# Embedding transposes two tiles behind, a bias moved to ScalarE, and routing steps packed two to a shared block

## The chip, the core and the metric

The kernel runs on one core of a Trainium2 chip as one program. TensorE (PE) multiplies matrices into PSUM, VectorE (DVE) and ScalarE (ACT) compute on PSUM and SBUF, GpSimd (POOL) works on SBUF and issues some transfers, SyncE (SP) issues most of the others. Each engine runs its own queue in order, and they wait for each other through semaphores. The metric is the device time in microseconds.

## The reference

```python
h = patches(x) @ W_proj.T + b_proj                  # 64 images x 36 tokens = 2304 tokens, 768 -> 192
h = h + attention(layernorm(h))
h = h + ffn(layernorm(h))

def attention(x):                                   # per image: 36 tokens, 12 heads of 64
    q, k, v = (heads(x @ W) for W in (Wq, Wk, Wv))
    q, k = elu(q) + 1, elu(k) + 1
    for i in range(3):                              # pairs of tokens: 36, 18, 9, 5 (padded)
        k, v = pair_mean(k), pair_mean(v)
        k = gelu(ln(k @ pool_W[i] + pool_b[i]) * pool_g[i] + pool_be[i])
    k = k / sqrt(tokens left)
    out = q @ (k.T @ v) / (q . sum(k) + 1e-6)
    for i in (2, 1, 0):
        out = gelu(ln(out @ exp_W[i] + exp_b[i]) * exp_g[i] + exp_be[i])
    return out @ Wo + bo

def ffn(x):                                         # expert: silu(min(x@W1, 10)) * clip(x@W3, +-10) @ W2
    scores = sqrt(softplus(x @ gate_w))
    top 2 of scores + gate_bias; weights = scores of the two / their sum
    return shared_expert(x) + sum over the two of weight * expert(x)   # 8 experts, hidden 768
```

## The kernel before

Tokens stand in 18 tiles of 128, or 6 chunks of 384; heads in 6 pairs, and two pairs are a couple, so the key map has 18 couples t (`ALL`). Matrices for PE are float16 in two parts, a high part and the low rest. The order on every engine is written out by hand, and a wait names a semaphore and a count; nothing is scheduled by a planner.

**Embedding** (the loop over `TILES` on each engine). PE makes tile t in PSUM bank t % 2 (`embed`, L918), waiting for `emb_read`. VectorE adds the bias into `resid` (L1752), takes the statistics (L1754, L1756); ScalarE makes the reciprocal deviation with Ln and Exp (`norm1`, L1344, L1346); VectorE writes the normalised row `x1row` (L1763), two buffers. PE turns it (`turn_x1`, three transposes, L927, bank 2 + t % 2), ScalarE copies the high parts of the turned tile into `x16` (L1352, L1355) and VectorE writes the low parts (`tokens_low`, L1738, L1739). PE's order is embed(t+1), turn(t). At tiles 6 and 8 ScalarE also makes the high parts of the key and query weights (L1361), at tiles 8, 10, 12 and 14 VectorE their low parts (`weights_low`, L1746). From some 31 us on GpSimd splits expert weights into parts beside all this (L824, L826, L828), loaded and stored by SyncE.

**Key stage** (the loop over t in `range(ALL)`). PE projects couple t (`project`, L946) into banks 4 to 7, waiting for the map of t-2; ScalarE takes exp (L1367), VectorE finishes the map (`finish_map`, L1769) and adds neighbouring tokens (`pool_couple`, L1775). Every second chunk of couples completes three first pooled maps m: PE multiplies with the centred weights (`kf_pe`, L402) in one bank pair, ScalarE squares for the variance (`ksq_act`, L428), VectorE adds the bias (`ky_dve`, L434), and PE sums the squares (`ks_pe`, L420). Product m+1 needs bank and so the bias of m (`late = 0`). VectorE also centres the weights of the maps in four pieces (`prepare`, L1796 to L1809) at t = 0 to 3, and reduces rows for the values at t = 7, 9, 11 (`pooled_rows`, L1782, L1784). Then come the two parts of the reciprocal deviation (`r_part`, L350, L352), a table load for Gelu (L1391), and the pooled stages.

**Shared expert and routing.** 36 blocks k (6 chunks by 6 hidden blocks). PE: `shared_gate_up(k)` (L1202, ten products), sometimes a transpose, `shared_down(k-2)` (L1214, nine). VectorE for block k: the clipped up part (L2012), the low part of block k-1 (`shared_low`, L2005), the product (L2025), and after it `routing(k)`, one piece of the choice of experts: `best` twice, weight sums, weights, copy of the prefix products of PE, five scan steps, places, tile counts, tile ends, slots of the first and of the second choice, expert table. In block `PREFIX_AT` PE makes the prefix products (L1173, L1174). When the slots are known (`slots_ready`) GpSimd scatters the 36 tile rows to their places in `slots` (L883), SyncE then loads row tiles (`load_row`), and PE turns the first in the last shared block and goes on to the 43 routed tiles (L1234 their gate and up products).

## Time and profile before

| | |
|---|---|
| median of 3 runs | 878.51 us (876.51 to 881.27) |
| the profiled execution | 878.35 us, its span 876.6 us |
| PE busy | 738.1 us (84%) |
| DVE busy | 659.7 us (75%) |
| ACT busy | 434.7 us (50%) |
| POOL busy | 424.2 us (48%) |
| chain that ended last | PE 58%, DVE 20%, issue 7%, ACT 7%, POOL 4%, DMA 3% |

The times below are microseconds from the start of the span. Busy time of an engine is the sum of its instructions; the chain of work that ended last is followed back from the last instruction, each time to what released it. The stages on this clock: embedding to 73, keys to 137, pooled stages to 199, queries to 231, core to 300, expansions to about 490, norm and routing scores to 516, shared expert to 614, routed tiles to the end.

### The profile page before, as it was taken

Reading aid. Unit: us, or ns where it says so; the run is one execution under the profiler, and the core shown is the slowest. Engines: PE = TensorE matmul, PEld = TensorE weight load, DVE = VectorE, ACT = ScalarE, POOL = GpSimd, SP = SyncE. Lnnn points to the kernel's source line nnn. Section 1 sums busy time; section 2 is a strip of 40 time slices with the busy share of each in tenths; the row PEclk is TensorE's granted clock in tenths of the full one; section 3 lists DMA queues with packets and bytes.
Section 4 is the critical chain, followed back from the end, with each engine's and each line's share of the span. In section 5 each row is a group of like instructions: output and inputs, shape, how many; then the busy total and the mean of one; then the engine's idle time right before and its main releaser. Section 6 shows DMA issues by size and latency. Waiting matters only on the chain.

```text
span 876.6 us, 18718 instructions
## 1 busy us (share of the span) xinstructions
PE 738.1 (84%) x5630; PEld 466.2 (53%) x5630; DVE 659.7 (75%) x1364; ACT 434.7 (50%) x795; POOL 424.2 (48%) x469
## 2 busy tenths in 40 slices
PE   5876787669899967678688787998899999999994
PEld 5764233235577611111377665676566666666663
DVE  3788888774576679678567568866499999999994
ACT  1433345645334467857633553454255555555552
POOL 7599989871022598787730000277033333333332
PEclk9999998858999979879699659999699999999998
DMA  9644344430100044344493750022722222222221
GB/s 338 234 129 139 118 134 134 127 119 1 64 3 1 2 127 129 116 135 125 126 363 77 305 243 1 24 69 73 206 37 37 37 37 37 37 37 37 36 27 18
DMA packets 64568, 88.56 MB, mean 101 GB/s; under 512 B 12688, under 2 KB 50752, under 8 KB 63344
## 3 DMA queue, kind: packets, MB, share of 16 engines
q1 hardware_dynamic: 53744, 69.66, 24.7%
q0 software_dynamic: 9488, 14.73, 8.6%
q10 hardware_dynamic: 1264, 3.17, 0.9%
q8 instruction: 50, 0.82, 0.4%
q14 instruction: 22, 0.18, 0.1%
HBM read 54.23 MB, written 33.31 MB: 100 GB/s over the span
## 4 chain that ended last, share of the span: by engine, by line
PE 58%; DVE 20%; issue 7%; ACT 7%; POOL 4%; DMA 3%; DVEq 0%; ACTq 0%; SPq 0%; POOLq 0%
PE psum L1234 16%; PE psum L1253 7%; PE psum L946 5%; POOL slots L883 4%; PE psum L1243 3%; DVE arena_b L557 3%; PE psum L533 2%; PE psum L522 2%; PE psum L1142 2%; PE psum L918 2%; PE psum L1039 2%; PE psum L509 2%; PE psum L1086 1%; PE psum L1051 1%; DVE arena_b L1769 1%
## 5 line engine op out<-in xcount | busy, mean ns | idle before, releaser
L1234 PE MATMUL psum<-arena,xT 128*128 x645 | 162.7, 383 | 0.1
L903 POOL DMA_INDIRECT out<-orow,dest x43 | 77.2, 1795 | 162.5 <-DVE orow L2054 159.8
L1538 ACT ACTIVATE arena_b<-psum 128x256 f32<-128x256 f32 x129 | 49.6, 384 | 116.0 <-PE psum L1234 116.0
L2044 DVE SCALAR_TENSOR_TENSOR arena_b<-arena_b 128x256 f16<-128x256 f32 (+1 forms) x258 | 97.8, 421 | 9.7
L824 POOL TENSOR_TENSOR hidT<-stage,scale 128x512 f16<-128x512 f32 (+1 forms) x81 | 82.6, 1020 | 32.1 <-DMA stage<-in_w 27.0
L828 POOL TENSOR_TENSOR stage<-stage,hidT 128x512 f16<-128x512 f32 (+1 forms) x81 | 91.1, 1125 | 6.3
L1234 PEld LDWEIGHTS psum<-arena,xT 128*128 128x128 f16 x645 | 61.6, 99 | 47.3 <-issue 2.4
L1253 PE MATMUL psum<-arena,hidT 128*128 x774 | 85.3, 246 | 0.8 <-DVE orow L2054 0.5
L826 POOL TENSOR_TENSOR stage<-stage,scale 128x512 f32<-128x512 f32 (+1 forms) x81 | 82.7, 1022 | 6.3
L541 ACT ACTIVATE arena_b<-arena_b,vecs 128x768 f32<-128x768 f32 x54 | 55.5, 1027 | 59.8 <-DVE arena_b L557 59.8
L1543 ACT ACTIVATE hidT<-psum 128x512 f16<-128x512 f16 x129 | 76.8, 595 | 1.3 <-PE psum L1243 1.2
L557 DVE TENSOR_TENSOR arena_b<-arena,psum 128x768 f32<-128x768 f32 x54 | 51.4, 951 | 30.7 <-PE psum L509 29.5
L946 PE MATMUL psum<-arena 128*128 128x384 f16 (+1 forms) x360 | 65.0, 338 | 8.3 <-DVE arena_b L1769 8.3
L1202 PE MATMUL psum<-stage,arena 128*128 128x384 f16 x360 | 67.0, 335 | 0.6 <-ACT stage L1501 0.6
L2037 DVE TENSOR_SCALAR arena_b<-psum 128x256 f32<-128x256 f32 x129 | 54.6, 423 | 12.9 <-ACT arena_b L1538 11.5
L1253 PEld LDWEIGHTS psum<-arena,hidT 128*128 128x128 f16 x774 | 62.3, 98 | 1.5 <-issue 1.2
L2047 DVE TENSOR_TENSOR arena_b<-arena_b 128x256 f16<-128x256 f32 x129 | 54.8, 425 | 4.4
L946 PEld LDWEIGHTS psum<-arena 128*128 128x128 f16 (+1 forms) x360 | 35.0, 100 | 39.6 <-issue 9.6
L1367 ACT ACTIVATE arena_b<-psum,log_scale_minus 128x768 f32<-128x768 f32 x36 | 32.4, 901 | 40.3 <-PE psum L946 40.2
L1243 PE MATMUL psum<-ident,arena_b 128*128 128x128 f16 x516 | 49.9, 219 | 0.1
L522 PE MATMUL psum<-arena_b,arena 64*64 64x384 f32 x288 | 35.5, 565 | 16.8 <-DVE arena L563 14.2
L1243 PEld LDWEIGHTS psum<-ident,arena_b 128*128 128x128 f16 x516 | 37.8, 98 | 20.6 <-DVE arena_b L2047 0.3
(244 smaller groups left out, 1443.0 us busy)
## 6 DMA issues: line engine op xcount, KB each, us to landing
stage<-in_w SPq DMA_DIRECT2D x54, 256.0 KB, 2.9
arena<-parts SPq DMA_DIRECT2D x8, 1536.0 KB, 13.9
arena<-in_patches SPq DMA_DIRECT2D x18, 384.0 KB, 8.7
parts<-hidT SPq DMA_DIRECT2D x54, 128.0 KB, 2.4
parts<-stage SPq DMA_DIRECT2D x54, 128.0 KB, 2.4
stage<-in_w SPq DMA_DIRECT2D x27, 192.0 KB, 2.4
arena<-parts SPq DMA_DIRECT2D x8, 576.0 KB, 20.7
xrow<-slots SPq DMA_DIRECT2D x43, 96.0 KB, 1.9
```

Of the source, the lines that this page charges most:

```text
L557: dve.tensor_tensor(zb2[:, b, :, :], q_y[:, p:p + 2, c * CHUNK:(c + 1) * CHUNK], psum[:, 0:2, 0:CHUNK], ALU.mult).then_inc(G.z_out, 1)
L824: pool.tensor_tensor(values[0:rows, b, 0:n], src, scale, ALU.mult).then_inc(split, 1)
L826: pool.tensor_tensor(src, src, scale, ALU.mult).then_inc(split, 1)
L828: pool.tensor_tensor(rests[0:rows, b, 0:n], src, values[0:rows, b, 0:n], ALU.subtract).then_inc(split, 1)
L903: pool.indirect_dma_start(out[:, :], bass.IndirectOffsetOnAxis(dest[:, m, 0:1], 0), orow[:, m % 2, :], None, compute_op=ALU.add).then_inc( ...
L946: mm = pe.matmul(bank[at + a][:, 0:CHUNK], w[0:rows, part, p * 128:(p + 1) * 128], x16[0:rows, x, c * CHUNK:(c + 1) * CHUNK], start=(x, pa ...
L1202: mm = pe.matmul(bank[2 * (k % 2) + to][:, 0:CHUNK], w13_all[:, at:at + 128], xS[:, c % 2, x, :], start=(x, half, w) == (0, 0, 0), stop=(h ...
L1234: mm = pe.matmul(bank[u][:, :], xT16[:, b, k, :], w13_all[:, ds(e * 2 * W13 + w * W13 + h * 2 * HIDDEN + u * 512, 512)], start=(k, h, w) = ...
L1243: mm = pe.transpose(bank16[3 + u][:, k * 128:(k + 1) * 128], hsplit[:, u, k // 2, (k % 2) * 128:(k % 2 + 1) * 128], ident16[:, :])
L1253: mm = pe.matmul(bank[6][:, 0:DIM], hidT[:, u, 2 * x + j, :], w2_all[:, ds(e * 2 * W2 + w * W2 + (2 * u + j) * DIM, DIM)], start=(u == 0 a ...
L1543: act.activation(hidT[:, u, :, :], bank16[3 + u][:, 0:512].rearrange("p (k t) -> p k t", k=4), ACT.Copy).then_inc(hidT_out, 1)
L2044: dve.scalar_tensor_tensor(out=dst, in0=sgate[:, u, :], scalar=SILU_LIMIT, in1=sup[:, u, :], op0=ALU.min, op1=ALU.mult).then_inc(hid_parts, 1)
```

## The change

- PE: `turn_x1` of tile t-2 follows `embed` of tile t (before: t-1). ScalarE copies the high parts of t-2 ahead of `norm1(t)` (`tokens_high`), VectorE makes the low parts of t-2 and waits for the transposes of t-2 before it writes the buffer of `x1row`.
- The first three pieces of `prepare` run in tiles 0, 1 and 2 of the embedding, the fourth after the first couple of the key stage.
- The bias of the nine first pooled maps is an Identity activation on ScalarE (`ky_act`), right after the Square of the same map; `kz_dve` of stage 0 waits for it.
- Routing pieces: two in blocks 1, 2, 4, 5, 6, 7 and one in block 8, the prefix products of PE in block 3 (before: one a block, with the prefix products in block 5, to block 14).

```diff
-        PREFIX_AT = 5
+        PREFIX_AT = 3
+        LATE = 5
+        ROUTING = {1: (1, 2), 2: (3, 4), 4: (6, 7), 5: (8, 9), 6: (10, 11), 7: (12, 13), 8: (14,)}
...
+        def ky_act(act, m):
+            c, j = divmod(m, COUPLES)
+            P, n, at = ks[0], F_CHUNK[0], map_bank(0, m)
+            act.activation(KBUF[0][:, 2 * j:2 * j + 2, c * n:c * n + n], psum[:, at:at + 2, 0:n], ACT.Identity,
+                           bias=bias_of(0)).then_inc(P.y_out, 1)
...
         def kz_dve(dve, i, q):
+            if i == 0:
+                dve.wait_ge(P.y_out, q + 1)
...
             embed(0, 0)
+            embed(0, 1)
             pe.wait_ge(consts_set, 3)
-            for it in range(TILES // 2 - 1):
-                embed(it, 1)
-                turn_x1(it, 0)
-                embed(it + 1, 0)
-                turn_x1(it, 1)
-            embed(TILES // 2 - 1, 1)
+            for t in range(2, TILES):
+                embed(*divmod(t, 2))
+                turn_x1(*divmod(t - 2, 2))
             turn_x1(TILES // 2 - 1, 0)
...
-            for t in range(TILES):
+            def tokens_high(t):
                 b, cols = t % 2, slice(t * TILE, (t + 1) * TILE)
-                norm1(t, b)
...
+            for t in range(TILES):
+                if t >= 2:
+                    tokens_high(t - 2)
+                norm1(t, t % 2)
...
+            tokens_high(TILES - 2)
+            tokens_high(TILES - 1)
...
                     ksq_act(act, 0, m)
+                    ky_act(act, m)
...
-                if t:
-                    tokens_low(t - 1)
+                if t >= 2:
+                    tokens_low(t - 2)
+                    dve.wait_ge(x1T_ps, t - 1)
+                if t < 3:
+                    prepare(t)
                 if t in LOW_AT:
                     weights_low(LOW_AT.index(t))
...
-            tokens_low(TILES - 1)
+            tokens_low(TILES - 2)
+            tokens_low(TILES - 1)
...
             for t in range(ALL + 1):
-                if t >= 4:
-                    pooled_y(t - 4)
...
-                prepare(t)
+                if t == 0:
+                    prepare(3)
...
-                if k:
-                    routing(k)
+                for piece in ROUTING.get(k, ()):
+                    routing(piece)
```

VectorE at the third embedding tile; its bias is `resid<-psum,bproj`, its normalised row `arena<-resid,mv,rs`. Before:

```order
L1752 TENSOR_TENSOR resid<-psum,bproj 128x192
L1754 BN_STATS stats<-resid 128x6
L1756 BN_AGGR mv<-stats 128x2
L1738 TENSOR_TENSOR arena<-psum,arena 128x128
L1739 TENSOR_TENSOR arena<-psum,arena 64x128
L1763 TENSOR_SCALAR arena<-resid,mv,rs 128x192
```

Now:

```order
L1794 TENSOR_TENSOR resid<-psum,bproj 128x192
L1796 BN_STATS stats<-resid 128x6
L1798 BN_AGGR mv<-stats 128x2
L1753 TENSOR_TENSOR arena<-psum,arena 128x128
L1754 TENSOR_TENSOR arena<-psum,arena 64x128
L1766 TENSOR_TENSOR arena<-arena,wmean 64x6x64
L1808 TENSOR_SCALAR arena<-resid,mv,rs 128x192
```

The place of the low parts is the same, but they belong to tile 0 where they belonged to tile 1, and a piece of `prepare` (L1766) stands ahead of the normalised row.

ScalarE in the key stage, at the first three pooled maps: exponentials of the key map (768 columns), Square into `arena_b`. Before:

```order
L1367 ACTIVATE arena_b<-psum,log_scale_minus 128x768 x7
L428 ACTIVATE arena_b<-psum,bcen 128x768
L1367 ACTIVATE arena_b<-psum,log_scale_minus 128x768
L428 ACTIVATE arena_b<-psum,bcen 128x768
L1367 ACTIVATE arena_b<-psum,log_scale_minus 128x768
L428 ACTIVATE arena_b<-psum,bcen 128x768
```

Now:

```order
L1381 ACTIVATE arena_b<-psum,log_scale_minus 128x768 x7
L430 ACTIVATE arena_b<-psum,bcen 128x768
L442 ACTIVATE arena<-psum,bcen 128x2x384
L1381 ACTIVATE arena_b<-psum,log_scale_minus 128x768
L430 ACTIVATE arena_b<-psum,bcen 128x768
L442 ACTIVATE arena<-psum,bcen 128x2x384
L1381 ACTIVATE arena_b<-psum,log_scale_minus 128x768
L430 ACTIVATE arena_b<-psum,bcen 128x768
L442 ACTIVATE arena<-psum,bcen 128x2x384
```

Each Square is followed by the bias of the same map (L442), with no table load between.

VectorE in shared block 7: up part, low part, shared result of the first chunk, product, and the routing behind it. Before:

```order
L2012 TENSOR_SCALAR arena_b<-psum 128x384
L2005 TENSOR_TENSOR hidT<-arena_b,hidT 128x384
L1997 SCALAR_TENSOR_TENSOR resid<-psum,resid 128x576
L2025 SCALAR_TENSOR_TENSOR arena_b<-arena_b 128x384
L1647 COPY arena_b<-arena_b 128x16
L1648 TENSOR_TENSOR arena_b<-arena_b 128x128
L1647 COPY arena_b<-arena_b 128x32
L1648 TENSOR_TENSOR arena_b<-arena_b 128x112
```

Now:

```order
L2006 SCALAR_TENSOR_TENSOR resid<-psum,resid 128x576
L2034 SCALAR_TENSOR_TENSOR arena_b<-arena_b 128x384
L1683 TENSOR_TENSOR ecount<-ecount 128x8
L1684 TENSOR_SCALAR ecount<-ecount 128x8
L1685 TENSOR_TENSOR arena_b<-arena_b,ecount 128x144
L1689 TENSOR_TENSOR arena_b<-arena_b 128x144
L1690 TENSOR_REDUCE small<-arena_b 128x18
L1691 CAST slot<-small 128x18
L1689 TENSOR_TENSOR arena_b<-arena_b 128x144
L1690 TENSOR_REDUCE small<-arena_b 128x18
L1691 CAST slot<-small 128x18
```

Where two scan steps stood, the slots of both choices are written, so the last of them is ready in block 7, not in block 13.

## Rows read from the trace of the kernel before

**Rows 1.** stage windows: us, then busy (count) of PE, PEld, DVE, ACT, POOL; clock, DMA, GB/s

```profile
13.10:73.50 60.40, 47.20 (x268) 41.44 (x268) 43.65 (x112) 24.31 (x75) 46.22 (x57) 0.94 0.60 209
73.50:137.00 63.50, 44.93 (x275) 18.36 (x273) 56.34 (x64) 26.33 (x31) 56.32 (x53) 0.97 0.42 129
...
612.40:622.20 9.80, 4.76 (x22) 2.63 (x23) 2.43 (x6) 1.40 (x3) 0.59 (x1) 0.57 0.86 186
```

**Rows 2.** timeline, embedding, one undisturbed tile: start, length, engine, line, names, idle before

```profile
26.37 0.55 PE L927 MATMUL psum<-ident,arena 128*128 128x128 f32 x3
...
26.75 2.12 PE L918 MATMUL psum<-arena_b,arena 128*128 128x192 f32 x12
...
28.43 0.38 DVE L1763 TENSOR_SCALAR arena<-resid,mv,rs 128x192 f32<-128x192 f32 x1
28.86 0.28 PEld L927 LDWEIGHTS psum<-ident,arena 128*128 128x128 f32 x3 [0.29 <-DVE arena L1763]
```

**Rows 3.** groups by line, VectorE, 13.1 to 73.5 us: busy, mean ns, idle before

```profile
L1763 DVE TENSOR_SCALAR arena<-resid,mv,rs 128x192 f32<-128x192 f32 x18 | 12.0, 669 | 3.3 <-ACT rs L1346 3.0
...
L1752 DVE TENSOR_TENSOR resid<-psum,bproj 128x192 f32<-128x192 f32 x18 | 6.4, 357 | 10.6 <-DMA gatew<-in_gatew 8.2 <-PE psum L918 1.6
...
L1738 DVE TENSOR_TENSOR arena<-psum,arena 128x128 f16<-128x128 f32 x18 | 5.3, 292 | 9.0 <-ACT arena L1355 9.0
L1746 DVE SCALAR_TENSOR_TENSOR arena<-arena 128x768 f16<-128x768 f32 (+1 forms) x4 | 5.2, 1308 | 0.1
```

**Rows 4.** timeline, scatter of the rows and start of the routed tiles

```profile
561.20 0.21 POOL L880 COPY arena_b<-small 128x18 f32<-128x18 f32 x1 [75.15 <-DVE slot L1676]
...
610.50 0.96 POOL L883 DMA_INDIRECT slots<-arena_b,slot  x1 [0.30 <-issue]
...
615.05 0.48 PE L1181 MATMUL psum<-ident,xrow 128*128 128x128 f16 x3 [3.92 <-DMA xrow<-slots]
...
628.51 0.81 PE L1234 MATMUL psum<-arena,xT 128*128 x3
```

**Rows 5.** groups by line, 73.5 to 137 us, key stage

```profile
L1769 DVE SCALAR_TENSOR_TENSOR arena_b<-arena_b,psum 128x768 f32<-128x768 f32 x18 | 17.1, 948 | 5.0 <-ACT arena_b L1367 4.9
...
L1775 DVE TENSOR_TENSOR arena<-arena_b 128x384 f32<-128x384 f32 x18 | 15.5, 860 | 0.6
...
L434 DVE TENSOR_SCALAR arena<-psum,bcen 128x768 f32<-128x768 f32 x9 | 9.1, 1008 | 1.1 <-ACT arena_b L428 1.1
...
L428 ACT ACTIVATE arena_b<-psum,bcen 128x768 f32<-128x768 f32 x9 | 8.1, 901 | 8.6 <-PE psum L402 8.5
...
L1782 DVE TENSOR_REDUCE arena_b<-arena 128x256 f32<-128x2048 f16 x3 | 6.8, 2271 | 0.0
...
L1788 DVE TENSOR_TENSOR arena<-arena,wmean 64x384 f32<-64x384 f32 x2 | 1.9, 974 | 0.1
```

**Rows 6.** line L1763 alone: shortest, median, longest ns

```profile
L1763 DVE TENSOR_SCALAR arena<-resid,mv,rs x18: 379/381/1242, 14.7 to 70.1; 128x192 f32<-128x192 f32 x18
```

**Rows 7.** timeline, key stage, two key products

```profile
118.69 1.80 PE L946 MATMUL psum<-arena 128*128 128x384 f16 x10
...
122.00 1.80 PE L946 MATMUL psum<-arena 128*128 128x384 f16 x10
```

**Rows 8.** timeline, GpSimd, end of the first weight split

```profile
201.28 0.62 POOL L845 COPY arena<-arena 64x120 f32<-64x120 f32 x2 [7.11 <-ACT arena L472]
```

**Rows 9.** timeline, shared expert, blocks 2, 3, 34 and 35

```profile
526.49 0.56 DVE L2012 TENSOR_SCALAR arena_b<-psum 128x384 f32<-128x384 f32 x1
...
530.21 0.56 DVE L2012 TENSOR_SCALAR arena_b<-psum 128x384 f32<-128x384 f32 x1
...
606.98 1.79 PE L1202 MATMUL psum<-stage,arena 128*128 128x384 f16 x10
...
609.35 1.79 PE L1202 MATMUL psum<-stage,arena 128*128 128x384 f16 x10
```

**Rows 10.** timeline, embedding, a slow embedding product

```profile
40.56 3.69 PE L918 MATMUL psum<-arena_b,arena 128*128 128x192 f32 x12
```

More of the change, by code:

```diff
@@ L1811, in prepare @@
                     dve.wait_ge(prep, PREP)
-            def pooled_y(t):
-                m = pooled_couple(t)
-                if m is not None:
-                    ky_dve(dve, 0, m)
+            for t in range(TILES):
+                b = t % 2
+                dve.wait_ge(embedded, t + 1)
+                dve.tensor_tensor(resid[:, t, :], bank[b][:, 0:DIM], bproj[:, :], ALU.add).then_inc(emb_read, 1)
+                dve.wait_ge(emb_read, t + 3)
+                dve.bn_stats(stats[:, b, :], resid[:, t, :]).then_inc(ln1_dve, 1)
+                dve.wait_ge(ln1_dve, t + 1)
+                dve.bn_aggr(mv1[:, b, :], stats[:, b, :]).then_inc(ln1_stat, 1)
+                if t >= 2:
[3 more added lines that the diff above has]
+                    prepare(t)
+                if t in LOW_AT:
+                    weights_low(LOW_AT.index(t))
+                dve.wait_ge(ln1_act, t * 2 + 2)
+                dve.wait_ge(ln1_stat, t + 1)
+                dve.tensor_scalar(x1row[:, b, :], resid[:, t, :], mv1[:, b, 0:1], rs1[:, b:b + 1],
+                                  ALU.subtract, ALU.mult).then_inc(x1_ready, 1)
@@ new lines, in _, with finish_map, pool_couple @@
+            tokens_low(TILES - 2)
+            tokens_low(TILES - 1)
+            def finish_map(S, dst, at, t):
+                dve.wait_ge(S[1], t + 1)
+                dve.scalar_tensor_tensor(out=dst, in0=kg[:, t % 2, :, :], scalar=SCALE, in1=psum[:, at:at + 2, 0:CHUNK],
+                                         op0=ALU.min, op1=ALU.max).then_inc(S[3], 1)
+            def pool_couple(t):
+                c, j = divmod(t, COUPLES)
+                dve.wait_ge(k_f[3], t + 1)
+                dve.tensor_tensor(kp1[:, 2 * j:2 * j + 2, c * (CHUNK // 2):(c + 1) * (CHUNK // 2)], kg[:, t % 2, :, 0::2],
+                                  kg[:, t % 2, :, 1::2], ALU.add).then_inc(k_f[4], 1)
@@ new lines, in _, with pooled_rows @@
+            xv = x16.rearrange("p h (i t) -> p h i t", t=TOKENS_PER_IMAGE)
+            def pooled_rows(h):
+                images = slice(h * IMAGES, (h + 1) * IMAGES)
+                dve.tensor_reduce(xp[:, images, 0:4], xv[:, h, :, 0:32].rearrange("p i (r t) -> p i r t", t=8),
+                                  AX.X, ALU.add).then_inc(xp_out, 1)
+                dve.tensor_reduce(xp[:, images, 4:5], xv[:, h, :, 32:36].unsqueeze(2), AX.X,
+                                  ALU.add).then_inc(xp_out, 1)
@@ L1829, in _ @@
                     pool_couple(t)
-                if t == ALL:
-                    pooled_y(ALL - 3)
-                prepare(t)
+                if t == 0:
+                    prepare(3)
                 if t in (7, 9, 11):
@@ L1836, in _ @@
             r_cols(dve, 0, 1, 0, CHUNK)
-            pooled_y(ALL - 2)
             kvar_dve(dve, 0, 2)
             kz_dve(dve, 0, 0)
-            pooled_y(ALL - 1)
             kz_dve(dve, 0, 1)
```

48 lines of the change are left out of this document (9 added, 39 removed).

## The prediction

> **What bounds the kernel now.** I read the stage windows first, then the timeline and the groups by line of the stages that the diff touches, then the chain of waits around the scatter. Everything between these stages (pooled maps, queries, attention core, expansions) keeps its instructions and waits on what the stages ahead hand over, so a microsecond saved ahead of it should arrive at the end.
>
> Embedding, 13.1 to 73.5 us: 18 tiles in 60.4 us [rows 1]. No engine is full: PE is busy 47.2 us of it, VectorE 43.65. An undisturbed tile takes 28.86 - 26.37 = 2.49 us: embedding products 2.12, then PE waits 0.29 for x1row (L1763) before the three transposes [rows 2]. Eighteen such tiles would be 45 us; the rest is tiles disturbed by a weights' split (L1746) or by L1763 itself. Of VectorE's idle time 9.0 us is the wait of `tokens_low` for ScalarE's hi parts (L1355), 3.0 for the row's rstd, 1.6 for PE [rows 3]. The loop is a ring through all three engines, and a delay on one is passed on to the others because only one tile lies between embedding and transpose.
>
> Key stage, 73.5 to 137 us: VectorE is busy 56.34 of 63.5 us [rows 1]. It is the bound.
>
> End of the shared expert: PE idles 3.92 us for the first routed rows and works at a granted clock of 0.57, that is mostly at 1.2 of 2.4 GHz, until tile 1 starts at 628.51. These rows hang on 36 scatters of GpSimd that start when the slots are known, at 561.20 [rows 1, 4].
>
> **Part 1, the embedding loop.** PE now turns tile t-2 after embedding t, ScalarE copies the hi parts of t-2 ahead of norm 1 of t, VectorE makes the low parts of t-2. The order of one tile on ScalarE is as before (two copies, Ln, Exp), and turn(t-2) still stands right behind embed(t), so the copies start no earlier within a tile; what is new is that x1row(t) has a whole further tile to be late in. PE needs 2.49 - 0.29 = 2.2 us a tile. VectorE needs six instructions: 0.36 + 0.36 + 0.18 + 0.29 + 0.29 + 0.38 plus some 0.04 each between, 2.1 us, undisturbed. So in the disturbed part VectorE sets the pace alone, and I count on its line: the wait of 9.0 goes except for the last tile, whose copies still follow its transposes directly (1.5 stays): -7.5. The 1.6 for PE goes. Of the 3.0 for rstd I take half, since ScalarE's two weight copies (1.47 each) still stand ahead of the next tile's work: -1.5. Added are the first three pieces of `prepare`, which leave the key stage. There they cost 0.94, 1.01 and twice 0.97 [rows 5], L1788; in tiles 0 to 2 GpSimd does not yet split weights, and one L1788 took 0.55 where it met nothing: +2.6. Sum -8.0. The wait of `x1row` for its buffer (x1T_ps, t-1) is new on VectorE; behind it stand L1763 and all of the next tile. It costs nothing, because `tokens_low(t-2)`, ahead of it in the same queue, already waits for ScalarE, which waited for the same transposes.
>
> Bounds: L1763 took 379 ns at best, 1242 at worst, 669 in the mean [rows 3, 6]; the long ones ended together with an instruction of GpSimd. Eleven tiles stay beside the split, which starts at 31 us. At 1242 each they cost 11 x 0.863 = 9.5 us of lengthening against 18 x 0.29 = 5.2 now: 4.3 worse. At best the embedding gains 10.
> The Trainium skill (SBUF — State Buffer, "SBUF: two separate sides") calls the port pair of VectorE and GpSimd an exclusive lock held for a whole instruction. By that rule a busier VectorE meets GpSimd more often; I give it as a rival below, with its price from the rows above.
>
> **Part 2, the key stage.** `ky` of the first pooled maps (L434, 9 x 1.008 = 9.1 us) leaves VectorE, with 1.1 us of wait ahead of it, for ScalarE, where the like Square on the same PSUM pair takes 901 ns (L428): 8.1 us there, beside 26.3 busy of 63.5 [rows 1, 5]. No table load is added in the order of ScalarE. `prepare` takes 3.9 us away. VectorE's load falls to 43 us, and then others limit, so I don't take all 14:
> - products 0 to 6: product t needs map t-2. Five maps (0.95), four poolings (0.86) and the last piece of `prepare` (1.6) give 9.8 us; before it was 15.1.
> - products 6 to 9 carry key maps and sums: PE's pitch is 122.00 - 118.69 = 3.31 [rows 7], 9.9 us in all; VectorE would need 8.3. ScalarE has exp, Square and bias, 2.7 of the 3.3, and the bias of m ends ahead of key map m+1, which needs the bank.
> - products 9 to 12 wait for VectorE, with two reductions L1782 (2.27 each, 2.7 with their small one) between: 8.2. Products 12 to 15, a reduction and a burst again: 10.1. To the first key map of the tail 6.2.
> - the tail (last three couples, two parts of r, table load): 10.1 for 9.3 before, since three biases of 0.9 now stand on ScalarE between Squares and r. Where the change loses, it is here: +0.8.
> The sum is 54.3 us, with 1 us for poolings that meet GpSimd 55.3, against 63.6 now (first map at 73.56 to the table load at 137.15): -8.3. Bounds: -5 if VectorE's poolings all take their longest, -10 if PE's clock is never lowered.
>
> Whether the 16.3 us survive: GpSimd ends the first split at 194.2 us by its own pace, and its next work waited 7.11 us for ScalarE until 201.28 [rows 8]. That work would be ready at 185, is done at 197, and PE asks for it after the queries, now at 231, then at 215. Eighteen microseconds of slack, so nothing is lost.
>
> **Part 3, the routing.** A steady shared block takes PE 609.35 - 606.98 = 2.37 us; VectorE's own three instructions take 1.41. With one piece of routing the VectorE block of `best` took 530.21 - 526.49 = 3.72 [rows 9]; a piece is 2.31 (`best`), 1.35, 1.14, 1.2, 1.04, 0.95, 0.87, 0.86, 1.17, 1.63, 0.87 us. I laid both engines out block by block from 522.57: VectorE 6.2 us for block 1, then 3.9, 1.4, 3.7, 3.2, 3.4 and, with the shared result, 4.6 for block 7. The slots are ready at 549.0 rather than 561.1, 12 us sooner. PE, which needs the low part of block k-1 for its down product, falls behind: block 10 starts at 550.7 rather than 547.6, and after block 15 it is 2.9 us late, since the old order still had pieces there.
> The scatter takes 610.50 + 0.96 - 561.20 = 50.3 us [rows 4] and ends near 599.5, the rows land by 603; PE ends the shared blocks at 614.0. So the scatter is off the path and PE's own work is what ends last: turn, first tile with warm clock, and tile 1 starts at 620.9 rather than 628.51: -7.6. The two last weight transfers of GpSimd (8.3 us for 1.5 MB) start at 614 and run beside the load of row block 2, which is needed at 622; it lands by then or a microsecond late. Bounds: -4 if PE falls 6 us behind, -9.
>
> **Sum.** The profiled execution took 878.35 us, its span is 876.6; the median of the three runs is 878.51. 878.35 - 8.0 - 8.3 - 7.6 = 854.4.
>
> **Rivals.**
> - Port: VectorE collides with GpSimd more than now. Embedding +4.3 as above, keys +3.7: 862. For it speaks that every long L1763 ended with an instruction of GpSimd; against it that L1763 is as long as GpSimd's rest at any phase, and 0.669 is already such a mean.
> - Stacked pieces: PE starves longer in blocks 1 to 8, or the first routed rows wait for something else (a transfer in the same queues), and part 3 brings nothing: 878.35 - 16.3 = 862. Against it: every wait in my layout is shorter than the 10 us that the scatter has to spare.
> - Better than laid out, with PE's clock at 2.4 GHz through both early stages, where one embedding took 3.69 us rather than 2.12 [rows 10]: 848.
> - The early gain is lost before the core, on GpSimd's split: 878.35 - 7.6 = 870.7. Against it the slack above.
> - Slower than before: the engine that now waits in small steps for VectorE is PE, and its clock stays at 1.2 GHz. Embedding product 3.69 for 2.12 makes the disturbed tiles 4.3 instead of 3.1 us, ten of them +12; the doubled key products add 2.7 in nine and 1.7 in nine more couples, +39. All of it would be +51; the change loses from about half of that on. At six tenths: 854.4 + 30.6 = 885. Against it: these stages had 0.94 and 0.97 granted, with longer waits than I expect [rows 1].
> The Trainium skill (TensorE: Matmul & The Clock Gate, "What's actually happening") says that throttled is the default and activity releases it; by that rule the shorter waits should lift the clock, not lower it.
>
> **Chances.** Forecast as laid out (849 to 860) 0.65; port 0.14; part 3 brings nothing 0.07; better 0.07; early gain lost 0.03; slower 0.04. The range 846 to 866 holds the first four with most of their own spread. A measurement of this kernel tells some 0.5% (4.4 us) from no change: faster by more than that 0.94, within it 0.02, slower 0.04.
>
> **What would show it.** Embedding: undisturbed pitch near 2.2, the wait of L1738's successor for ScalarE down from 9.0 to about 2, last low part near 65. Keys: no bias on VectorE, PE pitch 3.3 in the bursts, Gelu table load near 121. Routing: first scatter near 533 (16.3 earlier by the stages ahead, 12 by the pieces), no wait of PE for the first routed rows, clock near 1 at tile 0. It is wrong if the table load stays past 128, or if PE waits over 3 us for anything at the first routed tile.

## The result, and the profile after

| | |
|---|---|
| median before, 10 runs | 879.31 us (872.31 to 885.03) |
| median after, 10 runs | 849.75 us (844.62 to 854.38) |
| ratio, with its 95% interval | 0.9666 (0.962 to 0.9711) |
| profiled execution before, after | 878.35 us, 850.0 us |
| span before, after | 876.6 us, 848.1 us |

The forecast was 854.4 us with a range of 846 to 866; the profiled execution gained 28.35 us where 23.9 were forecast. The sum is compared with the spans here, 876.6 - 848.1 = 28.5.

The stage windows come first, with columns as in [rows 1]. The kernel after:

```profile
12.30:60.10 47.80, 42.15 (x268) 38.72 (x268) 42.21 (x116) 24.31 (x75) 34.23 (x47) 1.00 0.63 227
60.10:114.80 54.70, 45.11 (x275) 18.48 (x273) 45.23 (x51) 33.22 (x41) 48.02 (x44) 0.97 0.41 126
114.80:173.70 58.90, 39.93 (x226) 19.19 (x226) 43.74 (x66) 35.22 (x49) 49.27 (x48) 0.77 0.41 125
...
204.90:410.40 205.50, 164.23 (x1501) 72.78 (x1501) 144.96 (x167) 121.30 (x151) 133.46 (x164) 0.87 0.29 87
...
592.20:599.90 7.70, 5.99 (x52) 3.99 (x50) 5.05 (x11) 2.54 (x6) 1.16 (x2) 1.00 0.69 233
```

The same view of the kernel before, for the three stages that [rows 1] doesn't have (pooled stages; core and the expansions up to the first product of the output projection; end of the shared expert to the second routed tile):

```profile
137.15:199.30 62.15, 42.16 (x226) 20.32 (x226) 46.08 (x66) 35.08 (x49) 50.48 (x49) 0.74 0.40 123
...
231.20:432.60 201.40, 160.27 (x1500) 70.73 (x1500) 145.21 (x166) 121.50 (x151) 132.38 (x163) 0.89 0.29 88
...
611.10:628.50 17.40, 11.10 (x53) 6.65 (x53) 5.30 (x12) 2.78 (x7) 1.68 (x4) 0.61 0.82 205
```

The embedding is 12.5 us shorter and its granted clock rose from 0.94 to 1.00, with PE busy 42 us instead of 47 for the same 268 products. The key stage lost 9 us, with VectorE busy 45.2 of 54.7 us instead of 56.3 of 63.5. The pooled stages gained 3.2 us, and core with expansions lost 4.1, with the same instructions, and their clocks moved the same way, from 0.74 to 0.77 and from 0.89 to 0.87. The last row is the end of the shared expert: 7.7 us at full clock where 17.4 us at 0.61 stood.

For all kernels of this study I cut the program at six instructions that each of them has: VectorE's first resid, its first key map, the Gelu table load, PE's first and last gate and up products of the shared expert, and the gate product that the prediction calls the start of tile 1. Each number is the difference of two starts in the timeline, in us. "Middle" holds pooled stages, queries, core, expansions and scores. The last column runs to the end of the span.

| kernel | first resid at | embedding | keys | middle | shared | turn | routed |
|---|---|---|---|---|---|---|---|
| before | 13.13 | 60.43 | 63.59 | 378.81 | 93.39 | 19.16 | 248.1 |
| after | 12.29 | 47.92 | 54.56 | 379.28 | 96.35 | 9.54 | 248.2 |
| embedding and prepare alone | 13.41 | 48.98 | 60.95 | 376.94 | 95.06 | 18.56 | 248.5 |
| embedding alone | 13.36 | 47.36 | 66.76 | 376.51 | 94.77 | 16.44 | 249.2 |
| bias alone | 13.25 | 60.63 | 56.99 | 381.50 | 94.67 | 17.16 | 249.5 |
| routing alone | 12.45 | 59.88 | 64.35 | 379.57 | 96.50 | 9.53 | 248.3 |
| before, GpSimd's split late | 13.31 | 52.44 | 67.14 | 381.24 | 93.38 | 18.71 | 248.3 |
| after, GpSimd's split late | 12.42 | 42.70 | 52.52 | 400.33 | 96.34 | 9.54 | 248.0 |
| after, looser routing | 13.31 | 48.97 | 55.50 | 376.09 | 92.51 | 9.53 | 256.0 |
| after once more | 13.12 | 47.54 | 54.69 | 375.98 | 96.34 | 9.53 | 248.1 |
| after, stores ahead | 13.20 | 48.45 | 53.27 | 378.87 | 96.33 | 9.54 | 248.0 |
| after, looser routing, stores ahead | 12.33 | 47.92 | 54.47 | 372.54 | 92.50 | 9.53 | 248.6 |

After against before: 0.84 (start) + 12.51 + 9.03 - 0.47 - 2.96 + 9.62 - 0.07 = 28.5. The table also tells what is chance. The start varies by 1.1 us and the middle, whose instructions are the same in all twelve, from 372.5 to 381.5 (the after with a late split left out), at a mean granted clock of 0.84 to 0.87. So the 0.84 us at the start is no gain of the change, and a difference below some 5 us is read from the stage, not from the medians.

The stages that the change does touch vary as well. With the split early, the embedding is 59.9 to 60.6 us in the three kernels with the old loop and 47.5 to 49.0 in the six with the new loop and the pieces of `prepare`: a gain of 10.9 to 13.1. The key stage of the kernel before is the shortest of the four with bias and `prepare` on VectorE (63.6 to 67.1), so the 9.0 us are at the low end. Shared and turn together are 111.2 to 113.6 us in the five kernels with the old routing and 105.9 to 106.0 in the five with the packed one: 5.2 to 7.8.

VectorE in the embedding, by line (columns as in [rows 3], which it answers to), the kernel after:

```profile
L1808 DVE TENSOR_SCALAR arena<-resid,mv,rs 128x192 f32<-128x192 f32 x18 | 10.5, 582 | 1.6 <-issue 1.4 <-PE psum L937 0.2
...
L1794 DVE TENSOR_TENSOR resid<-psum,bproj 128x192 f32<-128x192 f32 x18 | 6.4, 356 | 7.8 <-DMA gatew<-in_gatew 7.3
L1761 DVE SCALAR_TENSOR_TENSOR arena<-arena 128x768 f16<-128x768 f32 (+1 forms) x4 | 5.4, 1346 | 0.1
...
L1753 DVE TENSOR_TENSOR arena<-psum,arena 128x128 f16<-128x128 f32 x18 | 4.7, 263 | 1.5 <-ACT arena L1362 1.5
...
L1766 DVE TENSOR_TENSOR arena<-arena,wmean 64x384 f32<-64x384 f32 x2 | 1.1, 550 | 0.0
L1774 DVE TENSOR_REDUCE wsum<-arena 128x6 f32<-128x768 f32 x1 | 0.9, 919 | 0.0
L1777 DVE TENSOR_SCALAR wmean<-wsum 128x6 f32<-128x6 f32 x1 | 0.2, 234 | 0.0
```

The low parts waited 9.0 us for ScalarE before and 1.5 now. The waits of 3.0 for ScalarE's rstd (the reciprocal deviation) and of 1.6 for PE's embeddings are gone; ahead of L1808 stand 1.4 us of "issue", 0.15 us in each of nine tiles. The pieces of `prepare` have come in with 0.9 + 0.2 + 1.1. The 7.3 us on a DMA lie before the first resid.

PE in the timeline, kernel after: three embeddings where nothing disturbs them, then the two transposes that a weights' low part delayed. It answers to [rows 2].

```profile
19.70 2.12 PE L928 MATMUL psum<-arena_b,arena 128*128 128x192 f32 x12
21.66 0.49 PE L937 MATMUL psum<-ident,arena 128*128 128x128 f32 x3
21.98 2.12 PE L928 MATMUL psum<-arena_b,arena 128*128 128x192 f32 x12
...
24.26 2.12 PE L928 MATMUL psum<-arena_b,arena 128*128 128x192 f32 x12
...
38.77 0.55 PE L937 MATMUL psum<-ident,arena 128*128 128x128 f32 x3 [0.99 <-DVE arena L1808]
...
45.19 0.55 PE L937 MATMUL psum<-ident,arena 128*128 128x128 f32 x3 [1.39 <-DVE arena L1808]
```

The pitch is 2.28 us and PE waits for nothing; it was 2.49 with 0.29 of wait. An undisturbed embedding tile now costs PE 2.28, VectorE about 2.1. PE waits for x1row in four tiles only, those in which VectorE has a weights' piece (1.35 in the mean) to do, for 1 to 1.4 us; in the kernel before it waited in ten, 14.3 us in all for 5.2 now.

The scatter and the start of the routed tiles, kernel after, timeline, answering to [rows 4]:

```profile
527.56 0.21 POOL L890 COPY arena_b<-small 128x18 f32<-128x18 f32 x1 [63.37 <-DVE slot L1691]
...
575.92 0.96 POOL L893 DMA_INDIRECT slots<-arena_b,slot  x1 [0.31 <-issue]
...
592.03 0.33 PE L1189 MATMUL psum<-ident,xrow 128*128 128x128 f16 x3
592.20 0.91 PE L1222 MATMUL psum<-arena,hidT 128*128 128x192 f16 x9
594.82 1.25 PE L1242 MATMUL psum<-arena,xT 128*128 x5 [1.71 <-ACT xT L1546]
...
599.94 1.24 PE L1242 MATMUL psum<-arena,xT 128*128 x5
```

The last scatter ends at 576.9, 15 us before PE turns the first routed rows. The 3.92 us of wait are gone, what is left is 1.71 for ScalarE's copy of the turned rows, and the first gate product (five matmuls) takes 1.25 us instead of the 2.31 that it took behind the wait.

The chain that ended last is now PE 61%, DVE 13%, ACT 4%, issue 4%, GpSimd and DMA 0%; DVE had 20% and GpSimd 4%.

### The profile page after: what moved, and what is told of

Same layout as the page of the kernel before. It is cut to its first block, busy times and chain, and to the rows that moved or that the text cites. A ratio compares the mean times of both kernels' runs of the same rounds, so it can differ in the third digit from the quotient of the medians.

```text
span 848.1 us, 18724 instructions
## 1 busy us (share of the span) xinstructions
PE 731.4 (86%) x5630; PEld 463.4 (55%) x5630; DVE 643.8 (76%) x1355; ACT 441.6 (52%) x804; POOL 423.2 (50%) x469
## 4 chain that ended last, share of the span: by engine, by line
PE 61%; DVE 13%; ACT 4%; issue 4%; DVEq 0%; DMA 0%; POOL 0%; POOLq 0%; ACTq 0%
PE psum L1242 16%; PE psum L1261 7%; PE psum L1210 5%; PE psum L954 4%; PE psum L1251 3%; PE psum L532 3%; DVE arena_b L567 3%; PE psum L543 2%; PE psum L1222 2%; PE psum L1150 2%; PE psum L1047 2%; PE psum L519 2%; PE psum L1094 2%; PE psum L1059 2%; ACT arena_b L551 1%
## 5 line engine op out<-in xcount | busy, mean ns | idle before, releaser
L1242 PE MATMUL psum<-arena,xT 128*128 x645 | 160.3, 379 | 1.7 <-ACT xT L1546 1.7
L834 POOL TENSOR_TENSOR hidT<-stage,scale 128x512 f16<-128x512 f32 (+1 forms) x81 | 81.8, 1010 | 38.4 <-DMA stage<-in_w 34.1
L532 PE MATMUL psum<-arena_b,arena 64*64 64x384 f32 x288 | 36.1, 574 | 17.5 <-DVE arena L573 14.3
## 6 DMA issues: line engine op xcount, KB each, us to landing
stage<-in_w SPq DMA_DIRECT2D x54, 256.0 KB, 2.9
```

Source lines behind the costliest of these rows:

```text
L834: pool.tensor_tensor(values[0:rows, b, 0:n], src, scale, ALU.mult).then_inc(split, 1)
L1242: mm = pe.matmul(bank[u][:, :], xT16[:, b, k, :], w13_all[:, ds(e * 2 * W13 + w * W13 + h * 2 * HIDDEN + u * 512, 512)], start=(k, h, w) = ...
```

## The experiments

**Embedding and prepare alone.** The full change with two of its parts taken back:

```diff
-        PREFIX_AT = 3
+        PREFIX_AT = 5
-        ROUTING = {1: (1, 2), 2: (3, 4), 4: (6, 7), 5: (8, 9), 6: (10, 11), 7: (12, 13), 8: (14,)}
+        ROUTING = {1: (1,), 2: (2,), 3: (3,), 4: (4,), 6: (6,), 7: (7,), 8: (8,), 9: (9,), ..., 14: (14,)}
...
-                    ky_act(act, m)
...
+                if t >= 4:
+                    pooled_y(t - 4)
```

> The kernel before with the new embedding loop (transposes two tiles behind, hi parts a tile late, first three pieces of prepare in tiles 0 to 2); bias of the first pooled maps and routing as before. Theory, after the trace of the changed kernel: the loop itself is worth what its stage window shows, -12.6 us, and the key stage, still bound by VectorE, gives back the 3.9 us of prepare, so -16 us, ratio 0.982. Rival (the sizes that I forecast): -8.0 - 3.9 = -12, ratio 0.986, and the rest of the embedding's gain needs nothing but another run's luck. A second rival: the early gain meets a wait of the core or of the weights' split and under 6 us arrive.

Measured: 863.76 us, ratio 0.9797 (0.9754 to 0.9839). Embedding 48.98 and keys 60.95 us: -11.45 and -2.64, together -14.1 in the profile. The theory's 16 lies between this and the medians' 17.6; the forecast's sizing of the embedding (-8.0) is too small. All of the gain arrived at the shared expert (it starts at 500.28 for 515.96 us), so nothing was lost on the way.

**Embedding alone.** As above, and prepare back in the key stage:

```diff
-                if t < 3:
-                    prepare(t)
...
-                if t == 0:
-                    prepare(3)
+                prepare(t)
```

> As the run before, but all of prepare stays in the key stage. Theory: in tiles 0 to 2 the three pieces (2.25 us) lie on VectorE's line, which sets the pace there, so the embedding stage is 2 us shorter than with them, about 45.5 us, and the key stage stays at 63.6 as before: -14.5 us in all, 1.5 us slower than with the move. Rival: the first tiles have a reserve in which prepare is free; then the embedding is 47.8 us in both and this kernel is 3.5 to 4 us slower than the one with the move.

Measured: 868.74 us, ratio 0.9873 (0.9823 to 0.9922). The embedding without the pieces is 47.36 us, 1.6 shorter than with them (2.25 us of instructions). That looks like the theory, by which they lie on VectorE's line, but the tiles say otherwise: counted from the first resid, the ninth tile's stands at 16.54 us without the pieces and at 17.04 with them. So they cost 0.5 us. In the first two tiles VectorE waits 0.60 us each for rstd without them, and with them it doesn't. The other 1.1 us come later, with the split: the 18 normalised rows lose 3.5 us to it here and 4.8 in the run before. The rival, a reserve in the first tiles, is nearer. Both stages took longer than expected: 47.36 us for 45.5, and 66.76 for 63.6 in the key stage, at a granted clock of 0.95 for 0.97. So the profile gained 12.2 us and not 14.5. Between the two profiles, moving `prepare` is worth 5.8 - 1.6 = 4.2 us, part of which is chance.

**Bias alone.** The kernel before, with `ky_act` and its wait in `kz_dve` as in the change, and no other part of it.

```diff
                     ksq_act(act, 0, m)
+                    ky_act(act, m)
...
-                if t >= 4:
-                    pooled_y(t - 4)
```

> The kernel before with the bias of the nine first pooled maps on ScalarE alone; embedding, prepare and routing as before. Theory: VectorE bounds the key stage with 56.5 of 63.7 us, loses 9 x 1.008 us and keeps the rest, so the stage falls to about 57 us, -6.5, ratio 0.9925. Rival: with the bias gone PE and ScalarE limit at once (pitch 3.31 in the bursts), the stage falls by 3 us only, ratio 0.997. A third: ScalarE's nine biases of 0.9 us delay exp and nothing is gained.

Measured: 871.11 us, ratio 0.9868 (0.9825 to 0.9911). The key stage is 56.99 us, -6.6: the theory. In ScalarE's groups for that stage the bias follows its Square with no idle time, and VectorE waits less for ScalarE's exp than before (3.5 us for 4.9 in [rows 5]):

```profile
L430 ACT ACTIVATE arena_b<-psum,bcen 128x768 f32<-128x768 f32 x9 | 8.1, 899 | 0.5 <-PE psum L404 0.3
L442 ACT ACTIVATE arena<-psum,bcen 128x768 f32<-128x768 f32 x9 | 8.1, 895 | 0.0
```

The stage ran at a granted clock of 1.00 where the kernel before had 0.97, and PE was busy 1.6 us less (43.46 for 45.02), so up to that much of the 6.6 may be clock. Against it, VectorE's poolings took longer, 906 ns in the mean for 860. The medians say more than the profile (-10.2 for spans of -2.9, since the middle of this execution was the longest of all but the after with a late split); the stage is what I go by.

**Routing alone.** The kernel before with `PREFIX_AT = 3` and the packed table `ROUTING` of the change.

```diff
-        PREFIX_AT = 5
+        PREFIX_AT = 3
...
-                if k:
-                    routing(k)
+                for piece in ROUTING.get(k, ()):
+                    routing(piece)
```

> The kernel before with the packed routing pieces alone. Theory: the shared stage is 3 us longer (PE behind VectorE in its first ten blocks), the stretch from its end to the second routed tile falls from 17.4 to 7.7 us, since rows are there and PE's clock stays up: -6.7 us, ratio 0.9924. Rival: what ends last there also hangs on the split's last transfers or on the transfers in the same queues, which all come 22 us earlier in the full change; alone, the packing brings 3 us or less.

Measured: 872.36 us, ratio 0.99 (0.9864 to 0.9936). Shared 96.50 (+3.1), turn 9.53 (-9.6): -6.5 us, as the theory says and as in the full change (+2.96, -9.62). The packing needs none of the other parts.

By stages the parts add up: -14.1 - 6.6 - 6.5 = -27.2 for -28.2 in the full change (-12.51 - 9.03 + 2.96 - 9.62). By medians they don't quite (-17.6, -10.2 and -9.0 for -29.6), and each of these carries 3 to 4 us of uncertainty.

**GpSimd's split late, in the kernel before and after.** Both get one more wait, for the last low part of the embedding:

```diff
+            pool.wait_ge(x1T_ready, 2 * TILES + 4)
             split_experts(0, FIRST)
```

> The kernel before, but GpSimd starts its split of the experts' weights only when the last embedding tile is done, so that no instruction of GpSimd lies beside most of the embedding; the split then comes later everywhere behind. Only the embedding stage (first resid to first map) is to be read. Theory (the ring magnifies collisions): 18 tiles at 2.49 and the six weight pieces of ScalarE and VectorE make 52 us rather than 60.4, and with the next run the gain of the new loop shrinks from 12.5 to 6 us. Rival: the collisions with GpSimd only stretch VectorE by 18 x 0.1 us; the stage stays above 57 us and the new loop gains 12 us with or without them.

> The full change with the same late start of GpSimd's split. Only the embedding stage is to be read. Theory: 18 tiles at 2.28 and the four low pieces of the weights, 46 us rather than 47.9; the new loop takes most collisions in its reserve, so little is left to gain. Rival: 42 us, the collisions still cost what they cost before.

Measured, whole kernels: 879.98 us before, ratio 1.0014 (0.9974 to 1.0055), and 860.24 after in two runs, ratio 0.9744 (0.9651 to 0.9838); both split later and lose by it behind the embedding. Measured in the embedding: 52.44 us before and 42.70 after, so the late split takes 8.0 us off the old loop and 5.2 off the new one. The group of the normalised row, of the kernel before and of the kernel after, each with the split late:

```profile
L1764 DVE TENSOR_SCALAR arena<-resid,mv,rs 128x192 f32<-128x192 f32 x18 | 6.9, 382 | 3.3 <-ACT rs L1347 3.0
...
L1739 DVE TENSOR_TENSOR arena<-psum,arena 128x128 f16<-128x128 f32 x18 | 5.2, 292 | 8.9 <-ACT arena L1356 8.9
L1747 DVE SCALAR_TENSOR_TENSOR arena<-arena 128x768 f16<-128x768 f32 (+1 forms) x4 | 3.8, 955 | 0.1
```

```profile
L1809 DVE TENSOR_SCALAR arena<-resid,mv,rs 128x192 f32<-128x192 f32 x18 | 6.8, 379 | 1.6 <-issue 1.4 <-PE psum L938 0.2
...
L1762 DVE SCALAR_TENSOR_TENSOR arena<-arena 128x768 f16<-128x768 f32 (+1 forms) x4 | 3.8, 955 | 0.1
```

L1763 fell from 669 to 382 ns in the mean and L1808 from 582 to 379: 5.2 and 3.7 us over 18 tiles. The weights' low parts fell from 1308 and 1346 to 955 ns, 1.4 and 1.6 us over four. In the new loop that is, rounded at the end, 5.2 us of lengthening for 5.2 of stage: beside the split VectorE sets the pace, and every collision is paid in full.

In the old one 6.6 us of lengthening stand against 8.0, but 1.2 of the 8.0 are no collision: counted from the first resid, the kernel before is 1.17 us behind at the seventh tile, at 28.9 us, when the split has not begun (31.3). Two of PE's embedding products there, kernel before, and then the first of them with the split late:

```profile
15.53 3.15 PE L918 MATMUL psum<-arena_b,arena 128*128 128x192 f32 x12
...
19.11 2.48 PE L918 MATMUL psum<-arena_b,arena 128*128 128x192 f32 x12
```

```profile
15.70 2.12 PE L919 MATMUL psum<-arena_b,arena 128*128 128x192 f32 x12
```

The two in the kernel before ran partly at 1.2 GHz, and VectorE waited 1.1 and 0.4 us for them. So 6.8 us are left for 6.6, and this pair doesn't show that the old ring magnifies collisions. Two other old loops, whose first tiles were not slow, do a little: bias alone has 6.7 us of lengthening and is 8.2 us above the 52.44, routing alone 6.1 and 7.4.

The theory's 52 us for the kernel before came. Its picture of a reserve in the new loop was wrong: the second run's rival, 42 us, is what came. The gain of the new loop without collisions is 52.44 - 42.70 = 9.7 us, between the 6 of the theory and the 12 of the rival. The old waits (8.9 for ScalarE, 3.0 for rstd) are there without any collision. Of the 12.5 us, then, 9.7 are the new order by itself, 1.2 the slow start of that one execution, and 1.6 fewer or shorter collisions.

The Trainium skill (SBUF — State Buffer, "SBUF: two separate sides") calls the shared port of VectorE and GpSimd a lock for a whole instruction. The means can't tell a lock from a shared bandwidth, but the ends agree with a lock: all eight L1763 of the kernel before that took over 450 ns ended 0.11 to 0.12 us after an instruction of GpSimd, as this longest one did. It started 0.09 us before that instruction, so the starts don't show who has to wait.

```profile
70.07 1.24 DVE L1763 TENSOR_SCALAR arena<-resid,mv,rs 128x192 f32<-128x192 f32 x1
...
70.16 1.04 POOL L824 TENSOR_TENSOR hidT<-stage,scale 128x512 f16<-128x512 f32 x1
```

The kernel after with the split late also shows what that costs: its middle is 21 us longer, and the loss lies at one place of the timeline:

```profile
55.10 1.04 POOL L834 TENSOR_TENSOR hidT<-stage,scale 128x512 f16<-128x512 f32 x1 [32.43 <-DVE arena L1755]
...
223.17 0.62 POOL L856 COPY arena<-arena 64x120 f32<-64x120 f32 x2
...
223.93 1.71 PE L1048 MATMUL psum<-arena 128*64 128x144 f32 x12 [25.70 <-POOL arena L856]
```

PE asked for GpSimd's first key blocks at 198.2 and had them at 223.9, 0.76 us after that copy started. That is the place of my fourth rival, and the section on the prediction comes back to it.

**Looser routing.** The slots are known in block 11, between the full change (block 7) and the kernel before (block 13).

```diff
-        PREFIX_AT = 3
-        ROUTING = {1: (1, 2), 2: (3, 4), 4: (6, 7), 5: (8, 9), 6: (10, 11), 7: (12, 13), 8: (14,)}
+        PREFIX_AT = 4
+        ROUTING = {1: (1,), 2: (2,), 3: (3, 4), 4: (6,), 5: (7,), 6: (8,), ..., 12: (14,)}
```

> The full change with its routing pieces laid looser: one piece a block, only the third and fourth together, the prefix products behind block 4, slots known in block 11 (in the full change in block 7, before in block 13). Theory: the full change has a reserve of 16 us between the last scatter and the end of the shared blocks and pays for it with PE 3 us behind VectorE; here the shared stage from the first product to the last falls from 96.4 to 94.5 us, the turn to the second routed tile stays at 9.5 us and the whole is 1.5 to 2 us faster than the full change. Rival: the late slots bring back the wait of PE for the first rows, the turn grows to 12 us or more and the kernel is slower than the full change.

Measured: 852.68 us, ratio 0.9647 (0.9586 to 0.9708), not to be told from the full change (0.962 to 0.9711). The shared stage is 92.51 us, 3.8 us shorter and even below the kernel before; the turn is 9.53, so PE did not wait for the first rows. Neither theory nor rival had what then came, 7.8 us more in the routed stage. The timeline of SyncE's queue and of PE, this kernel:

```profile
583.95 0.82 SPq L732 DMA_DIRECT2D xrow<-slots  x2
584.82 0.43 SPq L739 DMA_DIRECT2D dest<-slots  x1
585.29 5.73 SPq L743 DMA_DIRECT2D out<-resid  x5
591.44 19.93 SPq L732 DMA_DIRECT2D xrow<-slots  x4
...
588.00 0.33 PE L1189 MATMUL psum<-ident,xrow 128*128 128x128 f16 x3
...
603.16 0.50 PE L1189 MATMUL psum<-ident,xrow 128*128 128x128 f16 x3 [6.00 <-DMA xrow<-slots]
603.46 0.63 PE L1251 MATMUL psum<-ident,arena_b 128*128 128x128 f16 x4
603.88 1.17 PE L1261 MATMUL psum<-arena,hidT 128*128 x6
```

PE had turned the first rows at 588.0, and the load of the third tile's could have gone then; it went at 591.44, behind five stores of finished output of 288 KB each. It landed beside them and the 1.5 MB of weights that GpSimd had asked for at 588.78, 11.7 us later (the median of such loads in the full change between 575 and 615 us is 2.6 us). Behind the wait of 6.0 us PE works at a granted clock of 0.50 for 3 us: the transposes of the hidden rows take 0.63 instead of 0.39 us, the next gate product 2.15 instead of 1.24. That makes up the rest of the 7.8.

**Stores ahead of the wait for the scatter,** with the looser routing and, as a control, in the full change, beside the full change once more on the same chip:

```diff
             sp.wait_ge(x2T_ps, TILES)
+            for c in range(CHUNKS - 1):
+                sp.wait_ge(y_read, 3 * c + 3 + 1)
+                sp.dma_start(out[c * CHUNK:(c + 1) * CHUNK, :].rearrange("(t p) d -> p t d", p=TILE),
+                             resid[:, c * 3:c * 3 + 3, :]).then_inc(stored, 16)
             sp.wait_ge(scattered, 16 * 2 * TILES)
...
```

The same loop goes from its old place behind the first two row loads.

> The full change once more, beside the next two runs on the same chip: ratio 0.9666 as before, span near 848, tile 1 started 9.5 us after the last shared block, no wait of PE for rows behind it.

> The looser routing pieces, and the five stores of finished output (SyncE) put ahead of the wait for the scatter instead of behind the first row loads. Theory: with the looser pieces alone the rows of the third routed tile were asked for 3.4 us after PE had turned the first (591.44 for 588.00), behind five stores of 1.1 us issue each, and ended beside the last 1.5 MB of weights: PE waited 6.0 us. With the stores gone from there the rows are asked for at once, the wait falls below 1 us, and the shared stage keeps its 92.5 us: about 4 us faster than the full change, ratio 0.962. Rival: the rows are late because the transfer of 1.5 MB that starts at the same moment takes the engines, whoever stands ahead in SyncE's queue; then 5 us of wait stay and the kernel is 1 us or more slower than the full change.

> The full change with the same five stores ahead of the wait for the scatter, nothing else. Theory: in the full change the stores were issued and done 6 us before the row load of the third tile, so moving them changes nothing, within 0.3% of the full change. Rival: earlier stores contend with the scatter or with the weights of the experts and cost a microsecond or more; or they were in the way even there and it gains.

| | median us | ratio to before |
|---|---|---|
| after once more | 850.5 | 0.9673 (0.9622 to 0.9723) |
| looser routing, stores ahead | 843.3 | 0.9612 (0.9561 to 0.9663) |
| after, stores ahead | 849.77 | 0.9663 (0.961 to 0.9716) |

The control is as forecast: no difference. With the looser routing the wait is gone. SyncE and PE in the timeline of that kernel:

```profile
577.30 0.83 SPq L732 DMA_DIRECT2D xrow<-slots  x2
578.18 0.43 SPq L743 DMA_DIRECT2D dest<-slots  x1
581.95 26.15 SPq L732 DMA_DIRECT2D xrow<-slots  x6
...
581.38 0.33 PE L1189 MATMUL psum<-ident,xrow 128*128 128x128 f16 x3
...
590.37 0.33 PE L1189 MATMUL psum<-ident,xrow 128*128 128x128 f16 x3
```

The load goes 0.6 us after the turn and PE finds the rows there. Shared, turn and routed stage take 350.6 us (92.50 + 9.53 + 248.6) for 354.0 in the full change once more (96.34 + 9.53 + 248.1): 3.4 us, the 4 that I expected. The rest of the 7.2 us between the medians is no gain of the edit as far as the profiles show: there it is the middle, 372.5 for 376.0 us, which the edit does not touch. This is the fastest kernel of the study. Whether it helped that the load no longer stood behind the stores in their queue, or that it now reached the DMA engines ahead of the 1.5 MB (581.95 against 582.16), this run does not separate.

## Why the prediction was right, step by step

**Direction, place and order of the terms** held: three terms, with the sign and nearly the size forecast, and each of the three edits measured by itself (`prepare` as the difference of two runs). The total was 4.5 us short, and most of that is one term. Some of the closeness is luck: by the ranges under the table, other executions of the same stages would have given 10.9 to 13.1 us for the embedding, 8.1 to 13.9 for the keys (63.6 to 67.1 against 53.3 to 55.5) and 5.2 to 7.8 for the routing.

**Embedding, forecast -8.0, measured -12.5.** This is the term that was mis-sized. The waits went as told: 9.0 to 1.5 for ScalarE, 3.0 for the rstd to 1.4 of "issue" in its place, 1.6 to 0.2 for PE, 10.5 us where 10.6 were written. The 1.6 for PE went for another reason than the one given, though: they are the waits for the slow first products (1.1 + 0.4), and the old loop with the split late is without them too. The instructions of `prepare` took 2.2 of the 2.6 us forecast, but only some 0.5 of them lengthened the stage; the rest filled the rstd waits of the first tiles, which the sum had counted apart. What the sum lacked is VectorE's own work: it took the instructions as long as before, but busy time fell by 1.4 us although 2.2 us of `prepare` came in. L1808 accounts for 1.5 of it (582 for 669 ns) and L1753 for 0.5 (263 for 292 ns); the rest of the 3.6 is that the short instructions now follow each other without a wait and overlap by some 0.1 us each, 33.10 + 0.18 against a next start at 33.20 in one tile. Another 0.6 us are gaps too short to be put down to a wait. The check named in the prediction (last low part near 65) came out at 60.0 and told this early; so did the table load, at 114.8 where 121 was named, and the first scatter, at 528.4 where 533 was. The new wait of `x1row` for the transposes cost 0.2 us in 18 tiles, as argued.

**Key stage, forecast -8.3, measured -9.0.** The walk held piece by piece: products 0 to 6 in 9.7 us (forecast 9.8), 6 to 9 in 9.5 (9.9), 9 to 12 in 8.6 (8.2), 12 to 15 in 11.1 (10.1), to the first tail key map 5.9 (6.2), tail 9.8 (10.1). The one miss of a microsecond is a key product that ran mostly at 1.2 GHz (3.02 us for 1.80), behind the longest wait for VectorE in that stage:

```profile
88.03 3.02 PE L954 MATMUL psum<-arena 128*128 128x384 f16 x10 [2.61 <-DVE arena_b L1815]
```

**The way to the core.** The early gain arrived in full, but of the 18 us of slack that I claimed 12.6 were not there. This step of the prediction was wrong, and it cost nothing only because 5.4 were left. I wrote that GpSimd's blocks would be ready at 185 and wanted at 215. They were wanted earlier, since the stages ahead had gained 26 us by then and not 16, and were ready later. Kernel after, timeline:

```profile
199.16 1.42 POOL L848 MEMSET arena<- 128x768 f32 x2
200.65 0.62 POOL L855 COPY arena<-arena 64x120 f32<-64x120 f32 x2
...
206.83 0.96 PE L1047 MATMUL psum<-arena 128*64 128x144 f32 x12 [1.98 <-DVE arena L1815]
```

Taking the 0.76 us from copy to product of the late split, 206.83 - 200.65 - 0.76 = 5.4 us were left of the 18. Before, the copy waited 7.11 us for ScalarE [rows 8]; now GpSimd's own split ends last. It ended 6.4 us later than before (memset at 199.16 for 192.75), almost all of it in waits for the weights that it splits: 22.5 us ahead of L834 between 25 and 200 us, 15.9 before. The run with the late split shows the rest: its first stages were 7.1 us faster than those of the full change, and all of that and 13.9 more was lost here.

**Routing, forecast -7.6, measured -6.7.** PE was forecast to be 2.9 us late after the packed blocks, measured 2.96. The slots came 11.7 us sooner on the clock of the shared stage (527.45 - 494.05 = 33.4 for 561.1 - 515.96 = 45.1), forecast 12. The turn gained 9.6 us where 10.5 were laid out: the step left out was ScalarE's copy of the turned rows (1.71 us of wait), which the wait for the rows had hidden. Of the 9.6, PE's waits give 6.16 - 1.71 = 4.5 (3.92 and 2.24 before) and its products 11.10 - 5.99 = 5.1, because they ran at 2.4 and not at 1.2 GHz. The fear that the third tile's rows would land late behind the last transfers was written as "by then or a microsecond late". In the full change it cost nothing, since its stores were out 6 us before; in the looser variant it cost 6.0 us.

**Rivals.** Port collisions cost no more than before in the embedding: L1808 is shorter than L1763 was (582 for 669 ns), the weights' low parts are little longer (1346 for 1308). The poolings of the key stage took 884 ns in the mean for 860, 0.4 us in all and not 3.7. Stacked pieces cost what was laid out. The better case, a clock of 2.4 GHz through the early stages, came for the embedding (1.00) and not for the keys (0.97). The result lies near that rival's 848, but not by its mechanism: of the 12.5 us in the embedding, 1.2 are shown to be PE's clock. The slower case did not come: with shorter waits the clock went up in the embedding (0.94 to 1.00) and at the turn (0.61 to 1.00) and stayed at 0.97 in the key stage. The Trainium skill (TensorE: Matmul & The Clock Gate, "What's actually happening") says that activity releases the throttle, and these rows agree. The loss on GpSimd did not come, with 5.4 us to spare.

## What to carry to other kernels

In a ring of three engines the first thing to count is who waits for whom within one item; one more item between two steps took out some 9 us of waits (the 10.5 without PE's slow start) with no instruction fewer, and without collisions the order alone was still worth 9.7. After such a step ask who sets the pace now: here VectorE as soon as GpSimd works beside it, and every lengthened instruction is paid at full price.

Work that a slow chain hangs on (here 36 scatters) should start early enough and no earlier: 15 us of reserve cost 3 us of PE's time. But the reserve is not only that of the first consumer; five stores stood in the same queue behind it, and with the reserve spent they ended in front of a load that PE wanted.

When a gain goes through a stage without loss, write down how much slack is left there. By these rows the next microseconds gained ahead of the core would be lost after 5.4, unless GpSimd's split starts or ends sooner; no run here gains them with the split in its old place.

## What the runs showed that I had not expected

- The same 18 normalising instructions took 669 ns in the mean beside GpSimd's split and 382 without it, and each of the eight long ones ended 0.11 to 0.12 us after an instruction of GpSimd.
- Work put into the first tiles of the embedding was nearly free: 2.2 us of `prepare` put the ninth tile 0.5 us later.
- A stage with unchanged instructions differs from kernel to kernel: the key stage with bias and `prepare` on VectorE took 63.59 us at a granted clock of 0.97, 64.35 and 66.76 at 0.95 and 67.14 at 0.92, and the middle from 372.5 to 381.5 us at 0.87 to 0.84. The clock goes with it, but 64.35 and 66.76 at the same clock show that it is not all.
- A 96 KB row load with a median of 2.6 us took 11.7 us when it was asked for behind 1.4 MB of stores and beside 1.5 MB of weights.
- PE waits less and gets more clock: 1.00 was granted in the embedding of all eight kernels in the new order, 0.94 to 0.97 in the three in the old order, and 1.00 again in the old order once GpSimd's split came late.
